# Edge stage of a graph network: row numbers copied a block earlier, fewer waits, and another order on TensorE

### What does this kernel compute?

```python
src, dst = edge_index[0], edge_index[1]
m_input = jnp.concatenate([node_states[src], node_states[dst], edge_rel_emb], axis=-1)
h = jax.nn.relu(m_input @ W1 + b1)
messages = jax.nn.relu(h @ W2 + b2)
agg = jax.ops.segment_sum(messages, dst, num_segments=node_states.shape[0])
updated = node_states + jax.nn.relu(agg @ Wn + bn)
return _layer_norm(updated, gamma, beta)
```

### What does the change do?

In each step VectorE copies the row numbers of block v + 4 first of all, where it copied those of block v + 3 after the window addition; the array of row numbers gets one more, zeroed, block, which the last copy may read. Waits are left out on TensorE (seven in a step), ScalarE (two) and VectorE (two). TensorE takes the node sums of block v - 1 ahead of the feature transposition of block v + 2, and ScalarE copies them out in the same order.

```diff
--- before.py
+++ after.py
@@ -73,7 +73,7 @@
 
         adj = sb("adj", [P, NT, NP], BF16)
         arena = sb("arena", [P, 13248], F32)
-        src_idx = sb("src_idx", [P, NB, J], I32)
+        src_idx = sb("src_idx", [P, NB + 1, J], I32)
         drel = sb("drel", [P, NB, J], F32)
         base_row = sb("base_row", [1, NB], I32)
         w_a = sb("w_a", [P, D], F32)
@@ -879,10 +879,11 @@
 
             pe.wait_ge(loads[6], 80)
 
-            def inputs_t(i, v):
+            def inputs_t(i, v, first=False):
                 passed(pe, ec_loaded, i, v, by=16)
-                passed(pe, ec_onehot, i, v)
-                passed(pe, ect_out, i, v, back=1)
+                if first:
+                    passed(pe, ec_onehot, i, v)
+                    passed(pe, ect_out, i, v, back=1)
                 for j in range(J):
                     last = pe.transpose(ps[0:KE, 0, j * P:(j + 1) * P], ec[v % 2][:, j, :], ident_f[:, :])
                 last.then_inc(ec_used[v], 1)
@@ -890,7 +891,6 @@
             def hidden_t(i, v):
 
                 z_t = ps[:, 2 + v % 2, :]
-                passed(pe, h_ready, i, v, back=2)
                 passed(pe, g_loaded, i, v, by=64)
                 for j in range(J):
                     pe.matmul(z_t[:, j * P:(j + 1) * P], z_e[v][:, j * P:(j + 1) * P], ident_f[:, :],
@@ -900,9 +900,9 @@
                 pe.matmul(z_t, w_e[v % 2][0:KE, :], ec_t[0:KE, :], start=False, stop=True
                           ).then_inc(z_ready[v], 1)
 
-            def messages(i, v):
-                passed(pe, h_ready, i, v)
-                passed(pe, m_sum, i, v, back=1)
+            def messages(i, v, first=False):
+                if first:
+                    passed(pe, h_ready, i, v)
                 for j in range(J):
                     last = pe.matmul(ps[:, 5, j * P:(j + 1) * P], h_t[:, j * P:(j + 1) * P], w_c[:, :],
                                      start=True, stop=True)
@@ -911,8 +911,6 @@
             def sum_nodes(i, v):
 
                 passed(pe, msg_ready, i, v)
-                passed(pe, oh_e_ready, i, v)
-                passed(pe, sums_out, i, v, back=1)
                 for j in range(J):
                     last = pe.matmul(ps[0:WIN, 1, 0:D], oh_e[v][:, j, :], msg[:, j * P:(j + 1) * P],
                                      start=(j == 0), stop=(j == J - 1))
@@ -929,11 +927,11 @@
 
                 if left >= 1:
                     hidden_t(*at(i, v + 1))
-                if left >= 2:
-                    inputs_t(*at(i, v + 2))
                 if not first:
                     sum_nodes(*at(i, v - 1))
-                messages(i, v)
+                if left >= 2:
+                    inputs_t(*at(i, v + 2), first)
+                messages(i, v, first)
                 if not first:
                     window(*at(i, v - 1))
 
@@ -972,8 +970,8 @@
             with pe.If_ne(flag, 0):
                 scan(pe, MLP, scan_tile)
             with pe.Else():
-                inputs_t(0, 0)
-                inputs_t(0, 1)
+                inputs_t(0, 0, first=True)
+                inputs_t(0, 1, first=True)
                 hidden_t(0, 0)
                 step(0, 0, first=True)
                 for v in range(1, SLOTS + 1):
@@ -1214,8 +1212,9 @@
                 passed(act, z_ready, i, v, back=1)
                 act.activation(ec_t[0:KE, :], ps[0:KE, 0, :], ACT.Copy).then_inc(ect_out[v], 1)
 
-            def hidden_relu(i, v):
-                passed(act, z_ready, i, v)
+            def hidden_relu(i, v, first=False):
+                if first:
+                    passed(act, z_ready, i, v)
                 passed(act, m_ready, i, v, back=1)
                 act.activation(h_t, ps[:, 2 + v % 2, :], ACT.Relu, bias=cols[:, 0:1]).then_inc(h_ready[v], 1)
 
@@ -1225,14 +1224,13 @@
 
             def take_sums(i, v):
                 passed(act, sums_ready, i, v)
-                passed(act, win_ready, i, v, back=1)
                 act.activation(sums, ps[0:WIN, 1, 0:D], ACT.Copy).then_inc(sums_out[v], 1)
 
             def step(i, v, left=2, first=False):
+                if not first:
+                    take_sums(*at(i, v - 1))
                 if left >= 2:
                     inputs_out(*at(i, v + 2))
-                if not first:
-                    take_sums(*at(i, v - 1))
                 if left >= 1:
                     hidden_relu(*at(i, v + 1))
                 message_relu(i, v)
@@ -1275,7 +1273,7 @@
             with act.Else():
                 inputs_out(0, 0)
                 inputs_out(0, 1)
-                hidden_relu(0, 0)
+                hidden_relu(0, 0, first=True)
                 step(0, 0, first=True)
                 for v in range(1, SLOTS + 1):
                     step(*at(0, v))
@@ -1444,6 +1442,7 @@
             own.wait()
             dve.memset(words(20, 22), 0)
             dve.wait_ge(prep_out, 8)
+            dve.memset(src_idx[:, NB, :], 0)
             for a in (comb, drel):
                 dve.memset(a[:, NB - 1, 0:DUP // P], -1.0)
                 dve.memset(a[0:DUP % P, NB - 1, DUP // P:DUP // P + 1], -1.0)
@@ -1637,9 +1636,10 @@
 
             base_regs = [dve.alloc_register(f"dve_base{v}") for v in range(SLOTS)]
 
-            def block_start(i, v):
-
-                passed(dve, ec_used, i, v, back=2)
+            def block_start(i, v, first=False):
+
+                if first:
+                    passed(dve, ec_used, i, v, back=2)
                 passed(dve, sums_ready, i, v, back=SLOTS)
                 rel = drel[:, bass.ds(SLOTS * i + v, 1), :].rearrange("p a j -> p j a").broadcast_to([P, J, WIN])
                 w = win_i[:, :].rearrange("p (a w) -> p a w", a=1).broadcast_to([P, J, WIN])
@@ -1648,7 +1648,6 @@
 
             def add_bias(i, v):
                 passed(dve, m_ready, i, v)
-                passed(dve, sums_ready, i, v, back=1)
                 dve.tensor_tensor(msg.rearrange("p (j d) -> p j d", d=D), bank(5, J), over(bias_b, J),
                                   ALU.add).then_inc(m_sum[v], 1)
 
@@ -1734,12 +1733,12 @@
 
             def step(i, v, b=None, left=3, first=False):
 
+                if left >= 3:
+                    gather_index(*at(i, v + SLOTS))
                 if b is not None:
                     add_window(*at(i, v - 2), b)
                 if left >= 3:
-                    if not first:
-                        gather_index(*at(i, v + 3))
-                    block_start(*at(i, v + 3))
+                    block_start(*at(i, v + 3), first)
                 add_bias(i, v)
 
             with dve.If_ne(flag, 0):
@@ -1747,7 +1746,7 @@
             with dve.Else():
                 dve.sem_inc(part_added, 1)
                 for v in range(3):
-                    block_start(0, v)
+                    block_start(0, v, first=True)
                 dve.memset(agg_all, 0.0).then_inc(agg_zero, 1)
                 dve.wait_ge(agg_zero, 1)
                 step(0, 0, first=True)
```

### Where does the old version spend its time?

One profiled execution on the slowest core, in us unless ns is written; L12 is line 12 of the kernel. 1 busy time (PEld: TensorE's weight loads), 2 busy tenths in 40 slices (PEclk: granted clock), 3 DMA queues, 4 the chain that ended last, 5 costly groups with the idle time before them and its releaser, 6 DMA issues.

```text
span 1894.7 us, 35263 instructions
## 1 busy us (share of the span) xinstructions
PE 1607.5 (85%) x10288; PEld 1047.9 (55%) x10289; DVE 761.5 (40%) x2772; ACT 704.0 (37%) x1406; POOL 762.5 (40%) x798
## 2 busy tenths in 40 slices
PE   2777777998997888889998998999899999572996
PEld 1444445454546566666676666667666666431444
DVE  7998894112224322233233334323333333276004
ACT  4666664002001344454445444444544444302001
POOL 3000000000000677777776777777777777200000
PEclk9999996999998899999998999999999899885998
DMA  1000000001003333333333333333323233000001
GB/s 55 0 0 0 0 0 3 1 1 39 1 0 104 105 81 81 82 80 82 80 80 80 80 82 80 81 80 80 81 77 83 79 78 81 24 5 2 1 0 35
DMA packets 158371, 94.01 MB, mean 50 GB/s; under 512 B 120529, under 2 KB 143824, under 8 KB 158296
## 3 DMA queue, kind: packets, MB, share of 16 engines
q0 software_dynamic: 25088, 51.43, 9.5%
q1 hardware_dynamic: 133208, 41.60, 9.0%
HBM read 86.44 MB, written 6.52 MB: 49 GB/s over the span
## 4 chain that ended last, share of the span: by engine, by line
PE 25%; POOL 17%; issue 13%; DVE 6%; DMA 5%; ACT 2%; SPq 1%; DVEq 0%; POOLq 0%; ACTq 0%
POOL arena L669 17%; PE ps L788 6%; PE ps L907 4%; PE ps L917 4%; PE ps L900 3%; DMA arena<-x_w1a,idx 3%; PE ps L887 2%; PE ps L896 2%; PE ps L925 1%; DVE arena L1506 1%; PE ps L966 1%; DMA arena<-in_edge_attr 1%; DVE stats L1496 1%; DMA x_w1b<-arena 1%; DVE arena L1516 0%
## 5 line engine op out<-in xcount | busy, mean ns | idle before, releaser
L669 POOL DMA_INDIRECT arena<-x_w1a,idx x784 | 743.6, 948 | 860.3 <-issue 828.5
L788 PE MATMUL ps<-adj,arena 128*128 (+2 forms) x1575 | 315.6, 362 | 14.8 <-DVE arena L1471 8.1
L1646 DVE TENSOR_TENSOR arena<-win_i,drel 128x96 f32<-128x96 f32 x196 | 50.8, 259 | 497.0 <-PE ps L917 492.9
L788 PEld LDWEIGHTS ps<-adj,arena 128*128 128x128 bf16 x1575 | 146.1, 99 | 178.8 <-issue 28.1
L907 PE MATMUL ps<-w_c,arena 128*128 128x128 f32 x1568 | 230.8, 291 | 0.0
L1215 ACT ACTIVATE arena<-ps 88x512 f32<-88x512 f32 x196 | 115.8, 591 | 299.3 <-PE ps L887 295.5
L722 PE MATMUL ps<-arena 128*128 128x300 bf16 x784 | 165.0, 296 | 63.3 <-DVE arena L1458 63.3
L907 PEld LDWEIGHTS ps<-w_c,arena 128*128 128x128 f32 x1568 | 193.2, 194 | 41.2 <-issue 41.2
L917 PE MATMUL ps<-arena 128*24 128x128 f32 x1568 | 211.8, 279 | 2.2 <-ACT arena L1224 2.2
L900 PE MATMUL ps<-arena 88*128 88x512 f32 x392 | 206.3, 608 | 0.0
L1113 ACT ACTIVATE adj<-ps 128x300 f32 x392 | 166.7, 449 | 97.6 <-PE ps L727 91.9
(11 more groups left out here) (163 smaller groups left out, 1353.0 us busy)
## 6 DMA issues: line engine op xcount, KB each, us to landing
arena<-in_edge_attr SPq DMA_DIRECT2D x196, 128.0 KB
arena<-x_w1a,idx POOLq DMA_INDIRECT x784
arena<-x_w1b SPq DMA_DIRECT2D x196, 12.0 KB
x_spill<-arena SPq DMA_DIRECT2D x1, 1600.0 KB, 7.7
x_w1a<-arena SPq DMA_DIRECT2D x6, 256.0 KB, 2.3
x_w1b<-arena SPq DMA_DIRECT2D x6, 256.0 KB, 2.7
arena<-x_spill SPq DMA_DIRECT2D x6, 256.0 KB, 2.7
out_x<-arena SPq DMA_DIRECT2D x3, 512.0 KB
```

The costliest lines, as they stand in the source:

```text
L669: pool.indirect_dma_start(out=z_e[v][:, j * D:(j + 1) * D], out_offset=None, in_=xa_d[:, :], in_offset=bass.IndirectOffsetOnAxis(ap=idx[:, ...
L788: last = pe.matmul(ps[:, u, 0:w], parts[q][:, k, :], adj[:, k, bass.ds(c0, w)], start=(k == 0 and q == 0), stop=(k == NT - 1 and q == 2))
```

### What were the times without the change?

| | us |
|---|---|
| median of 3 runs | 1897.14 |
| lowest and highest | 1894.93 and 1903.05 |
| the profiled execution's own time | 1896.5 |
| its span in the profile | 1894.7 |
| busy: TensorE / GpSimd / VectorE / ScalarE | 1607.5 / 762.5 / 761.5 / 704.0 |

### Faster or slower?

The edit saved 1.6% of the run time.

The changed kernel took 1869.66 us, median of 4 runs (1866.91 to 1871.53), against 1900.10 us (1894.93 to 1903.61) for the kernel before in the same comparison: a ratio of 0.9841, 95% interval 0.9811 to 0.9871, so 1.6% faster. The profiled executions differ by 26.9 us (1896.5 and 1869.59).

What follows compares the result with a forecast made beforehand. The prediction took GpSimd's gathers as the edge stage's bound, with TensorE close behind: a ceiling of 30 us, some 34 over all gathers, of which about two thirds, 22 us, would be won, giving 1875 us, between 1861 and 1893.

Steps and rivals of the forecast that it cites:

- GpSimd was held back by some 30 us, and that is the ceiling: Edge stage: 698 gathers at 1.25 us need 870 of 900 us; the lost 30 us, some 34 over 784 gathers, cap the gain.
- two thirds: Edge stage: share of the ceiling expected as gain, 22 us, since TensorE's 849 us busy against GpSimd's 870 leaves little room.
- 26.5 us of it were waits on the copy: Edge stage: of GpSimd's 30 us held back, waits on VectorE's copy of the row numbers name 26.5 us.
- Moving the copy brings the gain: VectorE's step: copying one block earlier, ahead of the window addition, should nearly remove the 26.5 us and let GpSimd run ahead.
- The order is free, and brings nothing by itself: TensorE's step: its order is otherwise free; node sums coming directly after the hidden matmuls find messages ready; no gain counted.
- The waits left out shorten TensorE's program a little: TensorE's step: leaving out waits shortens its program a little; no size given.
- The way to the other side: Update steps: late activation makes node sums hold TensorE, 0.2 us in 196 blocks, 39 us, about 1914 us; slower by over 0.5%: 0.07.

### Why the prediction held, and where a step of it missed

The prediction was 1875 us, between 1861 and 1893; measured were 1869.66 us and a ratio of 0.9841, where 1875 over 1897.14 would be 0.9883. The direction and the range held. The reason was incomplete: the part of the change that the prediction took to bring little brings as much alone as the part that it counted on. That the time came out near 1875 us is in part luck, as GpSimd's own pace caps what the two bring together.

**The main cause.** Five times in the edge stage, when a node chunk is updated, the edge features come late, because their loads stand in SyncE's queue behind a load that waits for VectorE. TensorE stood still, its clock fell from 2.4 to 1.2 GHz for 7 to 14 us, and GpSimd, which gets its row numbers only as VectorE follows TensorE, stopped with it, for up to 3.0 us. GpSimd needs 1.246 us for each of 784 gathers, 977 us of a stage of some 1000 us, and can make up little of what it lost. The change does not remove the late features; it makes both engines lose less by them, and the kernel took 1869.66 us in place of 1900.10. The copy a block earlier lets GpSimd gather on, its longest wait now being 0.3 us; the new order keeps TensorE's clock up, which lost 10.2 us in place of 22.2 between 820 and 1600 us. That the features are a large part of it was shown on the kernel before: with only the waiting load moved out of their way it took 1884.49 us, 16 us less than before.

**GpSimd was held back by some 30 us, and that is the ceiling.** This held. The start of its last gather moved from 1622.6 to 1593.1 us, by 29.5, and a gather costs what it did. The gain by the medians is 30.4 us (26.9 between the two profiled executions): nearly all of the ceiling, where the prediction took two thirds. The sum behind it, 870 us for 698 gathers, is 698 x (0.947 + 0.30); with the rounded 1.25 it would be 872.5 and the ceiling 27 or 28 us.

**26.5 us of it were waits on the copy.** The size was misread. The 26.5 us were the gaps ahead of 41 gathers, and each holds the ordinary 0.30 us; net of that they are 26.5 - 41 x 0.30 = 14 us. The changed kernel still shows 23.5 us on the same line, in 77 waits of 0.3 us at most. The rest of what GpSimd lost stood under "issue", 212.6 us in 656 waits, or 16 us net of the gaps; its longest wait was 2.2 us and is 0.3 now.

**Moving the copy brings the gain.** Half right. With the copy moved alone the kernel took 1880.30 us, 19 of the 30 us: TensorE then never waited for rows between two updates, and its own pace, 19.60 us for four blocks and 27 us around an update, was the bound. Two thirds of the ceiling, because TensorE leaves little room, is what the prediction forecast for the whole change: it fits the copy alone.

**The order is free, and brings nothing by itself.** This is the step that missed. The prediction gave the order of TensorE's work no term, only the argument that the messages would be ready in time. They were: with the change TensorE's matmuls did not wait for them at the node sums between 700 and 1600 us (its weight loads, which overlap the matmuls ahead, did for 39.4 us in 52 waits, 0.8 us at the longest). But the order alone, with every wait kept and the copy where it was, took 1881.19 us, also 19 us less. With the node sums ahead of the feature transposition there is 1 us of work left to do while the features are on their way. In the update at 1000 us TensorE's wait for them fell from 2.67 to 1.50 us and the clock stayed at 2.4 GHz, so the next messages took 1.06 us in place of 2.08. Over all five updates the waits for features did not get shorter, 11.9 us against 9.8; what got less is the time at half clock, which from 820 to 1600 us lost 3.5 us in place of 22.2. A smaller part is that an ordinary step got 0.07 us shorter. The prediction had looked at one step of the timeline at 1011 us, whose matmuls of 1.91 us were at half clock, and took the slow step for an ordinary one: they take 1.02 us in an undisturbed step. Nor had it looked at the waits for features, 9.8 us in five waits, which lead to the five updates.

**The waits left out shorten TensorE's program a little.** Not seen. Order and fewer waits together took 0.9897 of the time before, the order alone 0.9901, within each other's intervals; these reach some 3 us to either side, and less than that would not show.

**The parts together.** 19 and 19 us do not add to 38: GpSimd's own pace stops the sum at 30. With three gathers a block instead of four, so that GpSimd is no bound, the changed kernel was 25.9 us faster than the kernel before (1833.61 against 1859.55 us). TensorE waited for rows 0.8 us in all in the slower of these two and not at all in the other, so the copy can matter little there, though no run moved it alone; that is what order and waits give when TensorE is the bound.

**The way to the other side.** Node sums that hold TensorE for a late activation were not seen: 2.2 us in all, behind 1600 us at the end of the stage, where the kernel before has the same 2.2, against the 39 that it would have taken.

### What carries over to other kernels?

When two engines are within a few per cent of each other, look for the rare step that stops one of them, not at the average step: late features in five iterations of 49 (four blocks each) cost 16 us here, as the kernel before showed when it was rid of them, and the change won 30. Work that needs nothing from a late transfer is worth trying ahead of the operation that waits for it, and a copy of row numbers as many blocks ahead as there are slots; here each gave 19 us alone, and both together 30. A step that is read from a timeline should be checked for its clock before it is taken for an ordinary one. A total of waits has to be read less the gap that every instruction has; the longest wait says at once whether there is more.

### What did the runs show of the hardware that was not expected?

The cost of an idle stretch is not its length alone. In the kernel before TensorE idled 1.63 and 2.67 us around 1003 us, and ran the 9 us behind at half clock; with the order changed it idled 1.78 and 1.50 us there, with one more microsecond of work between, and kept its clock. Over the five updates it idled 22.7 us before and 24.8 with the order changed, and lost 22.0 and 3.5 us of clock. Nor is there one length that decides: with the order changed, an update at 1165 us with idle stretches of 1.30 and 2.03 us was followed by about 3 us at half clock, and in the kernel with the chunk load moved an idle stretch of 1.78 us by about 7. So near such a stall the place of one microsecond of work went with several microseconds of clock. That this work is the cause is argued from the two orders; no run varied it by itself.

The eight matmuls of the messages took 1.16 us directly behind the node sums and 1.06 us behind the feature transposition, at full clock and with the same operands; the step as a whole got 0.07 us shorter, 4.29 to 4.22 us with three gathers. It comes with the order and not with the waits left out; no run isolates why.
